# First attention laid out by channels, with its softmax in PSUM, and a router without squares

**Profile.** The page is one execution under the profiler, slowest core; times in us unless marked ns, Lnnn a source line. Parts: engine busy times, 40 slices in busy tenths (PEclk is TensorE's granted clock), DMA queues, the critical chain, the costliest instruction groups (busy, mean ns, idle before and its releaser), DMA issues. The chain is left out here.

```text
span 1478.8 us, 28355 instructions
## 1 busy us (share of the span) xinstructions
PE 1247.2 (84%) x9208; PEld 600.4 (41%) x9208; DVE 1249.0 (84%) x1726; ACT 992.0 (67%) x1627; POOL 292.9 (20%) x331
## 2 busy tenths in 40 slices
PE   5853599999999949589999999999999989746874
PEld 3542466777777736212222222222222222234664
DVE  5986689899899984689999999999999989577974
ACT  1213477788888844168888888888888878534453
POOL 3870213133123103400000000000000000015652
PEclk8965599999999979679999999999999999777997
DMA  6100000000000002300111000101100040100001
GB/s 208 29 0 2 16 1 2 1 0 0 0 0 0 1 11 96 112 18 26 28 30 29 26 26 27 26 26 29 29 26 26 26 109 8 32 7 0 1 1 57
DMA packets 38077, 40.36 MB, mean 27 GB/s; under 512 B 7971, under 2 KB 26757, under 8 KB 38021
## 3 DMA queue, kind: packets, MB, share of 16 engines
q1 hardware_dynamic: 38020, 39.62, 9.5%
HBM read 26.75 MB, written 12.58 MB: 27 GB/s over the span
## 5 line engine op out<-in xcount | busy, mean ns | idle before, releaser
L1560 DVE TENSOR_REDUCE at_peak<-at_score_ps 128x2 f32<-128x1024 f32 x512 | 603.4, 1220 | 39.7 <-PE at_score_ps L1410 34.7
L1501 ACT ACTIVATE at_weights<-at_key_ps 128x512 f32<-128x512 f32 x1024 | 531.6, 603 | 100.0 <-PE at_key_ps L1433 100.0
L1433 PE MATMUL at_key_ps<-queries,keys 50*128 50x512 bf16 x1024 | 310.8, 387 | 29.0 <-ACT at_weights L1501 20.9
L1446 PE MATMUL at_out_ps<-at_weights,at_values 128*32 128x512 f32 x2048 | 277.4, 614 | 0.7 <-ACT at_weights L1501 0.7
L1410 PE MATMUL at_score_ps<-keys,queries 48*128 48x512 bf16 x1024 | 260.5, 396 | 19.4 <-DVE at_peak L1560 13.3
L1433 PEld LDWEIGHTS at_key_ps<-queries,keys 50*128 50x128 bf16 x1024 | 77.4, 94 | 361.5 <-ACT at_weights L1501 323.9
L887 PE MATMUL ex_down_ps<-ex_w_hi,ex_hidden_hi 128*128 128x128 f16 x1024 | 180.8, 221 | 19.0 <-DVE ex_hidden_lo L946 19.0
L915 ACT ACTIVATE ex_hidden<-ex_up_ps,ex_scales 128x1024 f32<-128x1024 f32 x128 | 142.6, 1114 | 64.1 <-PE ex_up_ps L875 64.0
L888 PE MATMUL ex_down_ps<-ex_w_lo,ex_hidden_hi 128*128 128x128 f16 x1024 | 180.7, 221 | 0.0
L889 PE MATMUL ex_down_ps<-ex_w_hi,ex_hidden_lo 128*128 128x128 f16 x1024 | 180.6, 221 | 0.0
L959 DVE SCALAR_TENSOR_TENSOR act<-ex_down_ps,ex_gates,act 128x128 f32<-128x128 f32 x512 | 144.1, 343 | 35.1 <-PE ex_down_ps L889 34.9
(11 more groups left out here) (273 smaller groups left out, 1470.9 us busy)
## 6 DMA issues: line engine op xcount, KB each, us to landing
keys<-k_terms SPq DMA_DIRECT2D x192, 32.0 KB
queries<-q_terms SPq DMA_DIRECT2D x192, 32.0 KB
heads_out<-at_out_sb SPq DMA_DIRECT2D x128, 32.0 KB, 1.6
q_terms<-hd_terms SPq DMA_DIRECT2D x8, 384.0 KB, 2.9
k_terms<-hd_terms SPq DMA_DIRECT2D x8, 384.0 KB, 3.4
ra_x_ch<-x_t SPq DMA_DIRECT2D x8, 256.0 KB, 3.5
moe_w<-w SPq DMA_DIRECT2D x1, 2048.0 KB, 8.7
out<-act SPq DMA_DIRECT2D x4, 512.0 KB, 4.3
```

Source lines behind the costliest of these rows:

```text
L1433: pe.matmul(key_ps[at % BANKS][:, :], keys[lines, slot, kt * P:(kt + 1) * P], queries[lines, slot, half * CHUNK:(half + 1) * CHUNK], start ...
L1446: mm = pe.matmul(out_ps[at:at + VCOLS, :], values[:, slot % 2, kt, hh, :], weights[:, kt % 2, hh, half * CHUNK:(half + 1) * CHUNK], start= ...
L1501: sc.activation(weights[:, kt % 2, hh, half * CHUNK:(half + 1) * CHUNK], key_ps[at % BANKS][:, :], ACT.Exp).then_inc(tile_used, 1)
L1560: dve.tensor_reduce(peak[:, slot, half, :, qt:qt + 1], score_ps[half][:, :, :], AX.X, ALU.max).then_inc(peak_done, 1)
```

**Old kernel.**

- time, median of 3: 1480.7 us (1479.23 to 1482.76)
- profiled execution: 1480.54 us, span 1478.8 us
- busy over the span: PE 1247.2, DVE 1249.0, ACT 992.0, POOL 292.9 us
- first attention with its normalization: to 129.8 us
- router, to the logits out of PSUM: 129.8 to 163.3 us

**Reference program.**

```python
# x: (4, 1024, 128)
qkv = x @ Wqkv.T + bqkv
q, k, v = jnp.split(qkv, 3, axis=-1)      # 4 x (1024 * 16 heads) x 8 each
scores = mask + scale * einsum('bnd,bmd->bnm', q, k)   # the mask is 0 in what is run here
out = einsum('bnm,bmd->bnd', softmax(scores), v) @ Wproj.T + bproj
x = layernorm(x + out)
# feed-forward: 14 routed experts (2 per token), 2 shared ones
gates = softmax(x @ router_w)
h = x * rsqrt(mean(x * x) + RMS_EPS) * rms_w   # per expert
...
```

**Modification.** Channels now lie on the partitions. q, k and v come out of three matmuls of 512 columns a tile, the sum over a head's channels is a matmul with a 128 x 32 matrix of ones, four of them into the four quarters of one PSUM bank's partitions, and the softmax works in that bank. Four matmuls spread the weights over the channels into two pairs of banks, VectorE weighs the values from there, and the sum over rows, the residual and the bias are summed up in PSUM by 24 matmuls a tile. GpSimd has only the products. The mean square that the router wants is worked out from the normalization's variance instead of from squares, the router's constants are loaded in the first stage, and its weight scales are taken up between the chunks. The core of the diff (of the new functions, the lines as they are now):

```diff
+X_TILES = (1, 1, 2, 4)
...
+            load_x(0)
+            sp.dma_start(w_qkv[:, :], a["l0_w_qkv"]).then_inc(w_qkv_in, 16)
+            for part in range(3):
+                sp.dma_start(b_qkv[:, part:part + 1],
+                             a["l0_b_qkv"].rearrange("o (k p) -> k p o", p=P)[part]).then_inc(b_qkv_in, 16)
+            sp.dma_start(mask[:, :], a["head_mask"]).then_inc(mask_in, 16)
+            load_x(1)
+            sp.wait_ge(spread_cleared, 1)
+            for n in range(ROWS):
+                sp.dma_start(spread_heads[RB * n:RB * n + H, :],
+                             a["head_mask"].rearrange("(h d) c -> h d c", d=HD)[:, 0, :]).then_inc(spread_in, 16)
+            load_x(2)
+            moe.load_up(sp, a)
+            sp.dma_start(w_proj[:, :], a["l0_w_proj"]).then_inc(proj_in, 16)
+            sp.wait_ge(cleared, 3)
+            sp.dma_start(b_proj[0:1, :], a["l0_b_proj"]).then_inc(proj_in, 16)
+            moe.load_constants(sp, a)
+            load_x(3)
+            sp.dma_start(x_tok[:, :, :], x_view).then_inc(x_tok_in, 16)
+            moe.load_down(sp, a)
+            for j in range(4, JT):
+                load_x(j)
...
+            def project_in(j):
+                pe.wait_ge(x_in[x_part(j)], 16 * X_TILES[x_part(j)])
+                for part in range(3):
+                    t = 3 * j + part
+                    wait_count(pe, qkv_kept, t - 1)
+                    pe.matmul(qkv_ps[t % 2][:, :, :], w_qkv[:, part * C:(part + 1) * C], x_ch[:, j, :, :],
+                              start=True, stop=True).then_inc(qkv_done, 1)
+            def sum_products(j):
+                pe.wait_ge(product_ready, j + 1)
+                if j == 0:
+                    pe.wait_ge(first_ready, 1)
+                wait_count(pe, probs_ready, j)
                 for n in range(ROWS):
+                    mm = pe.matmul(scores_ps[RB * n:RB * (n + 1), :, :], sum_heads[:, :],
+                                   prod[:, j % 2, n, :, :], start=True, stop=True, skip_group_check=True)
+                mm.then_inc(scores_done, 1)
+            def spread_weights(j):
+                pe.wait_ge(probs_ready, j + 1)
+                for n in range(ROWS):
+                    half, part = divmod(n, 2)
+                    rows = slice(RB * n, RB * (n + 1))
+                    if part == 0:
+                        wait_count(pe, pv_ready, 2 * (j - 1) + half + 1)
+                    mm = pe.matmul(spread_ps[half][:, part, :, :], spread_heads[rows, :], probs[rows, j % 2, :, :],
+                                   start=True, stop=True)
+                    if part == 1:
+                        mm.then_inc(spread_done, 1)
             def project_out(j):
+                pe.wait_ge(pv_ready, 2 * (j + 1))
                 wait_count(pe, summed, j)
                 for n in range(ROWS):
+                    pe.matmul(proj_ps[:, n, :], moe.ident[:, :], x4[:, n, j, :], start=True, stop=False)
+                    pe.matmul(proj_ps[:, n, :], row0[:, :], b_proj[:, :], start=False, stop=False)
+                    for m in range(ROWS):
+                        mm = pe.matmul(proj_ps[:, n, :], pv[:, j % 2, n, m, :], w_proj[:, :],
+                                       start=False, stop=(m == ROWS - 1))
                 mm.then_inc(projected, 1)
+            pe.wait_ge(w_qkv_in, 16)
+            project_in(0)
+            project_in(1)
+            pe.wait_ge(sum_heads_set, 1)
+            sum_products(0)
+            project_in(2)
+            for i in range(JT):
+                if i + 1 < JT:
+                    sum_products(i + 1)
+                if i == 0:
+                    pe.wait_ge(spread_in, 16 * ROWS)
+                spread_weights(i)
+                if i == 1:
+                    pe.wait_ge(proj_in, 32)
+                    pe.wait_ge(moe.constants_in, 16 * CONSTANTS)
+                    pe.wait_ge(x_tok_in, 16)
+                    pe.wait_ge(row0_set, 1)
+                if i > 0:
+                    project_out(i - 1)
+                if i + LEAD < JT:
+                    project_in(i + LEAD)
+            project_out(JT - 1)
...
             def keep_qkv(j):
+                for part in range(3):
+                    t = 3 * j + part
+                    sc.wait_ge(qkv_done, t + 1)
+                    if part == 0:
+                        wait_count(sc, product_ready, j - 1)
+                        if j == 2:
+                            sc.wait_ge(first_ready, 1)
+                    if part == 2:
+                        wait_count(sc, pv_ready, 2 * (j - 3))
+                    to = (q[:, j % 2, :, :], k[:, j % 2, :, :], v[:, j % 4, :, :])[part]
+                    sc.activation(to, qkv_ps[t % 2][:, :, :], ACT.Identity,
+                                  bias=b_qkv[:, part:part + 1]).then_inc(qkv_kept, 1)
             def exponent(j):
+                sc.wait_ge(shifted, j + 1)
+                sc.activation(scores_ps[:, :, :], scores_ps[:, :, :], ACT.Exp,
+                              scale=SCALE).then_inc(exp_ready, 1)
+            def keep_sum(j):
+                sc.wait_ge(projected, j + 1)
+                sc.activation(act4[:, :, j, :], proj_ps[:, :, :], ACT.Copy).then_inc(summed, 1)
+            sc.wait_ge(b_qkv_in, 48)
             keep_qkv(0)
             keep_qkv(1)
+            for i in range(JT):
+                exponent(i)
+                if i == 0:
+                    keep_qkv(2)
+                if i + LEAD < JT:
+                    keep_qkv(i + LEAD)
+                if i > 0:
+                    keep_sum(i - 1)
+            keep_sum(JT - 1)
             scalar_norm(sc, act, rstd, shift, norm)
...
+            def multiply(j, rows):
+                pool.wait_ge(qkv_kept, 3 * j + 2)
+                wait_count(pool, scores_done, j - 1)
+                row_products(pool, prod, q, k, j, rows).then_inc(product_ready, 1)
...
+            def shift_scores(j):
+                at = scores_ps
+                dve.wait_ge(scores_done, j + 1)
+                chain(dve.tensor_reduce(peak[:, :], by_position(at[:, :, :]), AX.X, ALU.max))
+                dve.tensor_tensor(at[:, :, :], at[:, :, :], peak[:, :].unsqueeze(1).to_broadcast([P, ROWS, P]),
+                                  ALU.subtract).then_inc(shifted, 1)
             def normalize(j):
+                at = scores_ps
                 dve.wait_ge(exp_ready, j + 1)
+                chain(dve.tensor_reduce(total[:, :], by_position(at[:, :, :]), AX.X, ALU.add))
+                chain(dve.reciprocal(total[:, :], total[:, :]))
+                wait_count(dve, spread_done, 2 * (j - 1))
+                dve.tensor_tensor(probs[:, j % 2, :, :], at[:, :, :],
+                                  total[:, :].unsqueeze(1).to_broadcast([P, ROWS, P]), ALU.mult).then_inc(probs_ready, 1)
+            def weigh_values(j):
+                dve.wait_ge(qkv_kept, 3 * j + 3)
+                wait_count(dve, projected, j - 1)
+                for half in range(2):
+                    dve.wait_ge(spread_done, 2 * j + half + 1)
+                    dve.tensor_tensor(pv[:, j % 2, 2 * half:2 * half + 2, :, :], spread_ps[half][:, :, :, :],
+                                      v[:, j % 4, :, :].unsqueeze(1).to_broadcast([P, 2, ROWS, P]),
+                                      ALU.mult).then_inc(pv_ready, 1)
+            def statistics(j):
                 dve.wait_ge(summed, j + 1)
                 for n in range(ROWS):
                     dve.bn_stats(stats4[:, n, j, :], act4[:, n, j, :]).then_inc(dve_step, 1)
                     chain.k += 1
+            dve.wait_ge(qkv_kept, 2)
+            row_products(dve, prod, q, k, 0, slice(0, ROWS - 1)).then_inc(first_ready, 1)
+            for i in range(JT):
+                shift_scores(i)
+                if i == 0:
+                    moe.find_up_peak(dve)
+                if i > 0:
+                    weigh_values(i - 1)
+                normalize(i)
+                if i == 0:
+                    moe.find_down_peak(dve)
+                if i > 1:
+                    statistics(i - 2)
+            weigh_values(JT - 1)
+            statistics(JT - 2)
+            statistics(JT - 1)
+            vector_norm(dve, chain, act, stats, mean, rstd, shift, tmp, norm, moe.mean_square)
...
+    if mean_square is not None:
+        chain(dve.tensor_tensor(tmp[:, :], tmp[:, :], rstd[:, :], ALU.mult))
+        chain(dve.tensor_tensor(tmp[:, :], tmp[:, :], rstd[:, :], ALU.mult))
+        dve.tensor_scalar(mean_square[:, :], tmp[:, :], RMS_EPS, None, ALU.add)
...
-            for c in range(CHUNKS):
-                wait_count(sc, ms_ready, c - 1)
-                sc.activation(square[:, c % 2, :, :], act[:, c * TPC:(c + 1) * TPC, :],
-                              ACT.Square).then_inc(squared, 1)
-            sc.wait_ge(mean_ready, 1)
-            sc.activation(rms[:, :], rms[:, :], ACT.Sqrt).then_inc(rms_ready, 1)
+            sc.activation(rms[:, :], moe.mean_square[:, :], ACT.Sqrt).then_inc(rms_ready, 1)
...
```

(211 more changed lines are left out.)

7 lines of the change are left out of this document (removed).

**Outcome.** Change in run time: +1.3%.

The changed kernel takes 1500.6 us (median of 4 runs, 1498.8 to 1510.0) where the kernel before, run beside it, takes 1481.7 us: slower by a ratio of 1.0133, 95% interval 1.0092 to 1.0174. The profiled execution took 1502.3 us, its span is 1500.5 us.

A forecast was written before the change was run, and what follows sets the result against it. The prediction took a ring of waits around TensorE to bound the first attention: 14.7 us a tile; less the router's 11 us, +4 us at full clock, plus about 25 us for a lowered clock, giving 1508 us, range 1472 to 1546.

The forecast's parts named there:

- put into a ring with the softmax: First attention: TensorE takes over VectorE's long reductions, and the new order of waits makes TensorE, VectorE and ScalarE wait in a circle.
- the wait had been put at 4.5: Each attention round: TensorE waits about 4.5 us for ScalarE's keeping and exponent, two sums' passes and a longer reciprocal.
- the period would be 14.7 us: First attention: a tile's round takes about 14.7 us instead of 10.4, from 10 to 12.5 us of TensorE work plus waiting.
- 25 us for a lowered clock: End of the first attention: at granted clock 0.50, the last three rounds alone cost about 25 us more.
- 14 us at full clock (near 144 us): First attention with normalization: at full clock it ends near 144 us instead of 130.
- 4: Whole kernel: at full clock, the longer attention less the router's gain adds 4 us.
- the second tile's weights would be ready near 39 us: Start of the first attention: the second tile's softmax weights are ready near 39 us, from which the stage's end was reckoned.
- the router would give back about 11 us: Router: about 11 us saved, as the squares before the first scaled tokens, which start 11.5 us in, go.
- the score matmuls overlap: First attention: the four 32-column score matmuls of a tile run side by side, about 1.1 us together.
- perhaps the spreading: First attention: spreading the weights over channels takes 1.1 us a tile if its row groups overlap, 3.4 if not.
- the time would end on the other side: Whole kernel: about 1468 us if the clock stays high, spreading overlaps and the start is shorter; faster was given 0.19.
- a shorter start: Start of the first attention: shorter than the forecast took it, one of three conditions for about 1468 us.

**Why the prediction was right, and where its sizes were off.**

The forecast was slower, 1508 us in a range of 1472 to 1546; measured were 1500.6 us against 1481.7. The main cause is the order of ScalarE's instructions in the new attention. It keeps a round's three projections and its output sum before it takes the next tile's exponent, though the scores for that exponent lie ready some 10 us earlier. TensorE makes the projections at the end of its round and cannot begin the next one before the softmax that hangs on that exponent. TensorE, VectorE and ScalarE so wait for one another once a round, and a round takes 16.9 us where the kernel before took 10.4. With nothing but the exponent moved ahead of those passes, the same instructions took 10.4 us a round and the kernel 1463.0 us instead of 1500.6, 19 us less than the kernel before. The attention ended 36.9 us earlier by it: TensorE sat idle 22.8 us less, and its same 560 instructions took 14.1 us less at a higher clock.

Point by point:

- That TensorE's work would rise and be put into a ring with the softmax: right. The trace shows 12.6 us of TensorE's work and 4.3 us of waiting in 16.9 us; the wait had been put at 4.5. Its six passes, from the keeping of v to the weights (0.69, 0.59, 0.60, 0.69, 0.95, 0.69), make 4.2.
- That the period would be 14.7 us: it was 16.9. The term that was mis-sized is the clock. At full clock the work took 10.4 us (with the exponent ahead), and with the wait of 4.3 that is the 14.7 of the forecast. The rounds were counted at full clock and 25 us for a lowered clock were put on the last three rounds. The runs show the price in every round instead: after each wait of 4.3 us TensorE begins at the lower of its two levels, the scores take 1.93 us instead of 1.07 and the spreading 2.09 instead of 1.14, the first projections a little longer as well, some 2.1 us together. The granted clock was 0.80 over a whole round, and 1.00 over a round with the exponent ahead, in which TensorE did not wait. In the tail, from the last weights to the end of the normalization, the clock was higher than before: 25.5 us at 0.77, where the kernel before had 24.2 us at 0.50.
- That the attention would end 39 us later, by 14 us at full clock (near 144 us) and 25 for the clock: it ended 30 us later, at 159.8. Of the 25 us the runs show 14.1, the difference that the order made to the same instructions. Without these it would have ended at 145.7 by an estimate that puts all of them into the ring. (The forecast's own terms, 14 less 11 for the router, make 3 us at full clock, where it says 4.) With 14 in place of the 25 the sum gives 1498 us, still slower than before; the total was 7 us too high by this term, less what the others fell short.
- That the second tile's weights would be ready near 39 us: they were at 40.0.
- That the router would give back about 11 us: it gave 9.8 between the two traces. With the router changed alone, and ScalarE's number of instructions as before, the kernel took 1472.5 us against 1480.6.
- That the score matmuls overlap, and perhaps the spreading: both do. With the exponent ahead the four score products took 1.07 us and the four spreading ones 1.14, where one full 512-column product takes 2.93 / 3 = 0.98 us, so they went 3.7 and 3.4 times as fast as four full ones. The Trainium skill gives in "TensorEngine Tiling (Array Packing)", Theoretical Speedup, a factor of up to four where a dimension is at most 32; these rows agree, with most of that factor.
- That the time would end on the other side, about 1468 us, with a high clock, overlapping spreading and a shorter start: the spreading overlapped, the start was 1 us longer than taken, and the clock was low (0.81 over the attention). Changing the order alone brought 1463.0 us, with the clock at 0.91 over the attention. No run has a high clock with the order as it was.

The trace of the changed kernel named GpSimd's product as what released the scores, 17.1 us in four waits. It was not: with the exponent ahead, the scores started 0.17 us after a product of the same line had begun and ran beside it. Two events that end about 0.1 us apart, as the product and the weights did, are told apart by the counts that the program waits for, or by moving one of them.

**What to carry to other kernels.**

When work is moved to another engine, write down for each engine the order of its instructions over one round and look for one that is ready early but stands behind one that is ready last; here that alone was worth 37.6 us, twice the loss that the change had brought. A wait in a round of matmuls costs more than its length where the clock falls with it: here 4.3 us of waiting cost 6.5. And when a change alters the number of an engine's instructions, compare the untouched stages too before the difference is put down to the change.

**What the runs showed of the hardware.**

Eight instructions of ScalarE in the first stages made the difference in how fast a loop ran 500 us later, in a stage that was the same in both runs. With the changed router on the attention of before, eight squares and their waits taken out of ScalarE's program and nothing put in their place, the second attention's key matmuls spanned 681.5 us, with 21 instruction packets on one queue between 820 and 1200 us and five gaps of 2.1 to 2.3 us of ScalarE, 85 us apart; with eight one-column copies in their place they spanned 644.4 us, and that queue moved nothing there. The whole kernel took 1505.6 and 1472.5 us. A gap of some 2.2 us made a pass of the loop 5.5 us longer, 85.0 instead of 79.5, as after the first one TensorE ran at a granted clock of 0.50 for 6.3 us. The Trainium skill says in "Runtime: NRT & Kernel Launch", Instruction fetch mechanics, that a taken branch whose target is not in the pages held at that time waits for a transfer of the page; the packets and the gaps agree, though the trace does not show whose instructions the packets carried. That a few instructions more or fewer can decide whether a loop is hit is what these two runs add; they do not tell the number of instructions from the place of those behind. The changed kernel itself is free of it: a single instruction packet in that stretch, as before.
